# Mixture-of-experts and attention kernel: one piece per batch, small steps between block groups, tokens scattered from SBUF

**Trace summary.** The page is one execution under the profiler, slowest core; times in us unless marked ns, Lnnn a source line. Parts: engine busy times, 40 slices in busy tenths (PEclk is TensorE's granted clock), DMA queues, the critical chain, the costliest instruction groups (busy, mean ns, idle before and its releaser), DMA issues.

```text
span 1938.2 us, 28376 instructions
## 1 busy us (share of the span) xinstructions
PE 1165.6 (60%) x7656; PEld 931.4 (48%) x7656; DVE 1018.1 (53%) x2659; ACT 454.8 (23%) x889; POOL 1052.3 (54%) x1041
## 2 busy tenths in 40 slices
PE   0423326899977878744654585488997777781000
PEld 0312215777766767513342344377786666670000
DVE  1355362444447675476866765644443766542333
ACT  0322202233322222303031223133332222220000
POOL 2037777773047760175744776577503676305776
PEclk9765567999989999876876787699998999896555
DMA  9596978999889998643432444499987999783333
GB/s 394 226 349 250 382 286 275 367 383 344 267 260 337 332 312 271 205 131 97 139 111 84 147 142 149 171 358 374 365 278 253 321 337 338 240 279 122 111 106 97
DMA packets 175094, 484.17 MB, mean 250 GB/s; under 512 B 34464, under 2 KB 108640, under 8 KB 146144
## 3 DMA queue, kind: packets, MB, share of 16 engines
q1 hardware_dynamic: 124064, 322.91, 48.7%
q0 software_dynamic: 50880, 159.45, 23.9%
HBM read 249.44 MB, written 232.78 MB: 249 GB/s over the span
## 4 chain that ended last, share of the span: by engine, by line
PE 17%; issue 13%; DVE 12%; DMA 8%; POOL 7%; SPq 3%; ACT 2%; POOLq 0%; DVEq 0%; ACTq 0%
POOL gat L487 7%; DMA rows<-z_sorted 5%; DVE X L686 4%; PE bank L994 4%; PE bank L1015 3%; PE bank L1038 3%; PE bank L979 2%; SPq L347 2%; PE bank L1057 1%; DMA e_out<-eo 1%; PE bank L1088 1%; DVE bn L706 1%; DMA gat<-e_out,idx 1%; DMA wdn<-in_w_dn_dram 1%; PE bank L1074 0%
## 5 line engine op out<-in xcount | busy, mean ns | idle before, releaser
L487 POOL DMA_INDIRECT gat<-e_out,idx x512 | 532.7, 1040 | 557.2 <-issue 422.0
L472 POOL DMA_INDIRECT z_sorted<-gat,idx x512 | 509.4, 995 | 319.7 <-DVE idx L858 164.5
L994 PE MATMUL bank<-wgu,zT 128*128 x3072 | 415.6, 291 | 22.5 <-issue 17.8
L994 PEld LDWEIGHTS bank<-wgu,zT 128*128 128x128 f32 x3072 | 377.9, 201 | 89.7 <-issue 89.7
L686 DVE SCALAR_TENSOR_TENSOR X<-gat,w,X 128x256 f32<-128x256 f32 x512 | 249.5, 487 | 168.3 <-DMA gat<-e_out,idx 152.1
L1015 PE MATMUL bank<-wdn,hT 64*128 64x256 f32 x1536 | 223.1, 410 | 91.0 <-DVE hT L662 85.5
L979 PE MATMUL bank<-ident,rows 128*128 128x128 f32 x1536 | 210.3, 282 | 93.9 <-DMA rows<-z_sorted 75.7
L979 PEld LDWEIGHTS bank<-ident,rows 128*128 128x128 f32 x1536 | 180.1, 146 | 104.5 <-DMA rows<-z_sorted 55.7
L1015 PEld LDWEIGHTS bank<-wdn,hT 64*128 64x128 f32 x1536 | 136.2, 190 | 135.8 <-DVE hT L662 96.3
L679 DVE COPY eo<-bank 128x512 f32<-128x512 f32 x192 | 132.8, 692 | 130.2 <-PE bank L1015 74.8
L662 DVE COPY hT<-bank 128x256 f32<-128x256 f32 x192 | 81.1, 423 | 221.7 <-PE bank L1003 215.7
(11 more groups left out here) (143 smaller groups left out, 961.0 us busy)
## 6 DMA issues: line engine op xcount, KB each, us to landing
rows<-z_sorted SPq DMA_DIRECT2D x96, 1024.0 KB
e_out<-eo SPq DMA_DIRECT2D x96, 1024.0 KB
wdn<-in_w_dn_dram SPq DMA_DIRECT2D x768, 64.0 KB
z_sorted<-eo POOLq DMA_DIRECT2D x12, 2048.0 KB, 36.9
z_sorted<-eo SPq DMA_DIRECT2D x12, 2048.0 KB, 24.2
z_rows<-zr SPq DMA_DIRECT2D x32, 256.0 KB, 3.8
gat<-z_rows SPq DMA_DIRECT2D x8, 1024.0 KB, 5.6
wgu<-in_w_gu_dram SPq DMA_DIRECT2D x8, 1024.0 KB, 16.3
```

The lines of the kernel that those rows point to most:

```text
L472: pool.indirect_dma_start(z_sorted[n % 2], bass.IndirectOffsetOnAxis(idx[:, n % 2, j, k:k + 1], 0), gat[:, j, :], None, bounds_check=SLOTS ...
L487: pool.indirect_dma_start(gat[:, (j % 2) * TOPK + k, :], None, e_out[n % 2], bass.IndirectOffsetOnAxis(idx[:, n % 2, j, k:k + 1], 0), boun ...
L994: mm = nc.tensor.matmul(bank[GU][:, j * P:(j + 1) * P], zT[:, j, kc, :], wgu[:, kc * P:][:, bass.ds(e[j], P)], start=(kc == 0), stop=(kc = ...
```

**Old kernel.**

- time, median of 3: 1921.11 us (1916.76 to 1926.54)
- the profiled execution's own time: 1940.49 us
- its span in the trace: 1938.2 us, mean granted TensorE clock 0.813
- PE / DVE / ACT / POOL busy: 1165.6 / 1018.1 / 454.8 / 1052.3 us (60% / 53% / 23% / 54%)
- DMA moved: 484.17 MB, mean 250 GB/s
- hardware DMA queue / software (indirect) queue: 48.7% / 23.9% of 16 engines' span
- gathers (gat<-e_out) x512: 532.7 us busy, 1040 ns each
- scatters (z_sorted<-gat) x512: 509.4 us busy, 995 ns each
- gate/up matmuls x3072: 415.6 us busy, first at 306.5, last at 1747.4 us

**Computes.**

```python
x = x + 0.5 * ffn(layernorm(x))
x = x + attn(layernorm(x))
x = x + 0.5 * ffn(layernorm(x))

def attn(x):                                  # B, T, D = 4, 1024, 256
    r, k, v = sigmoid(x @ Wr.T), x @ Wk.T, x @ Wv.T
    scale = exp(pos[:, None] * log(clip(sigmoid(decay), 1e-7))[None])
    state = cumsum(k * v / clip(scale, 1e-10), axis=1) * scale
    out = r * state                           # normalised over (T, D) of a batch
    return (normed(out) * gn_weight + gn_bias) @ Wo.T

def ffn(h):                                   # E = 64 experts, I = 64, TOP_K = 8
    shared = sigmoid(h @ sg.T) * ((silu(h @ s_gate.T) * (h @ s_up.T)) @ s_down.T)
    p, idx = top_k(softmax(h @ router.T), 8)  # p then divided by its sum
    # sum over the 8 chosen experts e of p_e * ((silu(h @ g_e.T) * (h @ u_e.T)) @ d_e.T)
    return experts + shared
```

**Modification.**

- A piece is now one batch of one FFN: eight pieces of 128 blocks (64 filled, 64 for padding), 1024 blocks in all where there were 768. Each batch of the first FFN has z_sorted and e_out of its own, and the second FFN uses them again; all four z_sorted are filled with zeros at the start (67 MB, before 50).
- There is no stretch of attention and routing left: only batches 0 and 1 are routed ahead of the blocks. All other routing, attention and combining stands as small steps between the quads of pieces 0 to 7, and uses two PSUM banks (S0, S1) in turn.
- The normalised tokens of a batch stay in SBUF (zs) and are scattered from there; the trip through z_rows is gone.
- Gathers come in groups of four rows, with three buffers (before eight rows, two buffers). Output rows (eo) are buffered and stored by quads of four blocks, before by octs of eight. Down weights have two buffers, before three.
- ScalarE evicts both halves of the transposed rows (before, VectorE took one) and its queue issues the loads of rows.

```diff

-HB = 2
-HT_TILES = HB * TILES
 PAIRS = TILES // 2
-PASSES = 2 * B // HB
-BLK = HT_TILES * TOPK + E
 QB = 4
-QUADS = BLK // QB
 OB = 2 * QB
-OCTS = BLK // OB
-SLOTS = BLK * P
+PIECES = [(f, part) for f in range(2) for part in ((0,), (1,), (2,), (3,))]
+UNITS = 2 * B
+BLKS = [len(part) * TILES * TOPK + E for _, part in PIECES]
+QUADS = [n // QB for n in BLKS]
+OCTS = [n // OB for n in BLKS]
...
-def route_steps(n, h):
-    yield "ln_f", n, h
+def route_steps(u):
+    p, i = piece_of(u)
+    yield "ln_f", u
     for s in range(PAIRS + 3):
-        yield "route", n, h, s
-    yield "top", n, h
-    yield "rank", n, h
-
-
-def slot_steps(n):
-    yield "slots", n, 0
-    yield "zin", n, 0
-    yield "slots", n, 1
-    yield "zin", n, 1
-    yield "table", n
-    if n == 0:
-        yield "scale", 0
-        yield "scale", 1
-
-
-def weight_steps(n):
-    for h in range(HB):
-        for s in range(3):
-            yield "wts", n, h, s
-
-
-def spread(*lists):
-    order = [((i + 1) / (len(steps) + 1), k, step) for k, steps in enumerate(lists) for i, step in enumerate(steps)]
-    return [step for _, _, step in sorted(order, key=lambda x: x[:2])]
-
-
-def attended_half(n):
-    b = (n % 2) * HB
-    return (list(attend_steps(b)) + spread(list(attend_steps(b + 1)), list(route_steps(n, 0)))
-            + list(route_steps(n, 1)))
-
-
-def block_steps(n, tiles):
-    yield "begin", n
-    for q in range(QUADS):
-        yield "quad", n, q
-        if tiles and q >= 3 and q % 2 == 1:
-            yield tiles.pop(0)
-    yield "end", n
-    yield from tiles
+        if s < PAIRS or s >= 3:
+            yield "rt1", u, s
+        if 1 <= s < PAIRS + 2:
+            yield "rt2", u, s
+    yield "top", u
+    yield "rank", u
+    if i == len(PIECES[p][1]) - 1:
+        for k in range(i + 1):
+            yield "slots", p, k
+        yield "table", p
+    for s in range(3):
+        yield "wts", u, s
+
+
+def combine_steps(u):
+    for j in range(TILES):
+        for h in range(TOPK // GRAN):
+            yield "tile", u, j, h
+
+
+def block_steps(p, *placed):
+    due = sorted((a + (z - a) * (i + 1) / (len(steps) + 1), k, i, step)
+                 for k, (a, z, steps) in enumerate(placed) for i, step in enumerate(steps))
+    yield "begin", p
+    for q in range(QUADS[p]):
+        yield "quad", p, q
+        while due and due[0][0] < q + 1:
+            yield due.pop(0)[3]
+    yield "end", p
+    for _, _, _, step in due:
+        yield step
 
 
 def schedule():
-    for n in range(2):
-        yield from route_steps(n, 0)
-        yield from route_steps(n, 1)
-        yield from slot_steps(n)
-        yield from weight_steps(n)
-    tiles = [[("tile", n, j) for j in range(HT_TILES)] for n in range(PASSES)]
-    yield from block_steps(0, [])
-    yield from block_steps(1, tiles[0])
-    yield ("drain",)
-    yield from spread(attended_half(2), tiles[1])
-    yield from slot_steps(2)
-    yield from spread(attended_half(3), list(weight_steps(2)))
-    yield from slot_steps(3)
-    yield from weight_steps(3)
-    yield from block_steps(2, [])
-    yield from block_steps(3, tiles[2])
-    yield from tiles[3]
+    R = [list(route_steps(u)) for u in range(UNITS)]
+    A = [list(attend_steps(b)) for b in range(B)]
+    C = [list(combine_steps(u)) for u in range(UNITS)]
+    yield from R[0]
+    yield from R[1]
+    yield "scale", 0
+    yield "scale", 1
+    yield from block_steps(0, (0, 15, R[2]), (15, 31, R[3]))
+    yield from block_steps(1, (8, 28, C[0]))
+    yield from block_steps(2, (0, 12, A[0]), (2, 18, C[1]), (12, 24, R[4]), (24, 32, A[1]))
+    yield from block_steps(3, (0, 12, R[5]), (6, 22, C[2]), (22, 32, A[2]))
+    yield from block_steps(4, (0, 12, R[6]), (0, 16, C[3]), (16, 32, A[3]))
+    yield from block_steps(5, (0, 14, R[7]), (10, 26, C[4]))
+    yield from block_steps(6, (4, 22, C[5]))
+    yield from block_steps(7, (4, 22, C[6]))
+    yield from C[7]
+
+
+POOL_ORDER = "S0 S1 S2 S3 C0 C1 S4 C2 S5 C3 S6 C4 S7 C5 C6 C7".split()
 
 
...
-                    sp.wait_ge(eb_full, g - 2)
+                    sp.wait_ge(eb_full, g - 1)
                 for j in range(QB):
-                    sp.dma_start(wdn[(j % 2) * I:(j % 2 + 1) * I, g % 3, j // 2, :],
-                                 w_dn[bass.ds(e[j], 1)].rearrange("o i c -> (o i) c")).then_inc(wdn_in[g % 3], GOLD)
-
...
+
+            def store_quad(p, q):
+                g = QUAD0[p] + q
+                sp.wait_ge(ea_used, g + 1)
+                sp.wait_ge(eb_used, g + 1)
+                o, j = q // 2, QB * (q % 2)
+                dst = e_out[PIECES[p][1]][o * OB * P:(o + 1) * OB * P, :].rearrange("(p j) c -> p j c", j=OB)
+                sp.dma_start(dst[:, j:j + QB, :], eo[:, g % 2, :, :]).then_inc(eo_out[g % 2], GOLD)
...
+            sp.wait_ge(zero_set, 1)
+            for i in range(1, len(parts)):
+                for k in range(fills(i)):
+                    fill(sp, i, k)
...
+            def scatter(u):
+                p, i = piece_of(u)
+                part = PIECES[p][1]
+                if u < B:
+                    pool.wait_ge(zero_out[p], fills(p) * GOLD)
+                pool.wait_ge(idx_done, u + 1)
+                pool.wait_ge(z_done[0], (u + 1) * PAIRS)
+                for j in range(TILES):
                     for k in range(TOPK):
-                        pool.indirect_dma_start(z_sorted[n % 2], bass.IndirectOffsetOnAxis(idx[:, n % 2, j, k:k + 1], 0),
-                                                gat[:, j, :], None, bounds_check=SLOTS - 1,
-                                                oob_is_err=False).then_inc(scattered[j], GOLD)
...
+            def gather(u):
+                p, i = piece_of(u)
+                part = PIECES[p][1]
+                last = QUAD0[p] + QUADS[p]
+                for k in range(2):
+                    pool.wait_ge(eo_out[k], GOLD * last // 2)
+                for j in range(TILES):
+                    for h in range(TOPK // GRAN):
+                        g = granule(u, j, h)
+                        if g < RING:
+                            for k in range(len(parts)):
+                                pool.wait_ge(zero_out[k], fills(k) * GOLD)
+                        else:
+                            pool.wait_ge(combined, g - RING + 1)
+                        for k in range(GRAN):
+                            at = h * GRAN + k
+                            pool.indirect_dma_start(gat[:, g % RING, k, :], None, e_out[part],
+                                                    bass.IndirectOffsetOnAxis(idx[:, u % B, j, at:at + 1], 0),
+                                                    bounds_check=BLKS[p] * P - 1,
+                                                    oob_is_err=False).then_inc(gathered[g % RING], GOLD)
+
...
+            for k in range(fills(0)):
+                fill(pool, 0, k)
+            for name in POOL_ORDER:
+                (scatter if name[0] == "S" else gather)(int(name[1]))
...
             def evict_z(g):
-                act.wait_ge(za_full, g + 1)
                 if g:
                     act.wait_ge(gu_full, g)
-                nc.scalar.activation(zT[:, 0:2, :, :].rearrange("p j k t -> p (j k t)"), bank[ZA][:],
-                                     ACT.Copy).then_inc(za_used, 1)
+                for k, done, free in ((0, za_full, za_used), (1, zb_full, zb_used)):
+                    act.wait_ge(done, g + 1)
+                    nc.scalar.activation(zT[:, 2 * k:2 * k + 2, :, :].rearrange("p j k t -> p (j k t)"),
+                                         bank[(ZA, ZB)[k]][:], ACT.Copy).then_inc(free, 1)
...
             def evict_e(g):
                 act.wait_ge(ea_full, g + 1)
-                if g >= 4:
-                    act.wait_ge(eo_out[g // 2 % 2], GOLD * (g // 4))
-                else:
-                    act.wait_ge(zero_out[1], ZPARTS * GOLD)
-                b = QB * (g % 2)
-                nc.scalar.activation(eo[:, g // 2 % 2, b:b + QB - 1:2, :], bank[EA][:].rearrange("p (j c) -> p j c", j=2),
+                if g >= 2:
+                    act.wait_ge(eo_out[g % 2], GOLD * (g // 2))
+                nc.scalar.activation(eo[:, g % 2, 0:QB - 1:2, :], bank[EA][:].rearrange("p (j c) -> p j c", j=2),
                                      ACT.Copy).then_inc(ea_used, 1)
...
+                    if q % 2 == 0 and q // 2 + 2 < OCTS[p]:
+                        load_rows(p, q // 2 + 2)
...
-            def combine(n, j):
-                t = (n % 2) * HT_TILES + j
-                dve.wait_ge(gathered[j % 2], TOPK * GOLD * (n * TILES + j // 2 + 1))
-                for k in range(TOPK):
-                    ins = nc.vector.scalar_tensor_tensor(out=X[:, t, :], in0=gat[:, (j % 2) * TOPK + k, :],
-                                                         scalar=w8[:, n % 2, j, k:k + 1], in1=X[:, t, :],
+            def combine(u, j, h):
+                g = granule(u, j, h)
+                t = (u % B) * TILES + j
```

(179 more changed lines are left out.)

533 lines of the change are left out of this document (219 added, 314 removed).

**Forecast.** PE and DMA were taken as nearly full in the blocks, with about 0.9 us per quad free. 1921 + 340 + 50 - 425 + 135 - 80 - 50 = 1891, plus 15 for the output buffer: 1905 us, range 1790 to 2040.

**After the run.** Run time went up by 23.0%.

The changed kernel took 2366.56 us (median of 4, 2361.37 to 2372.48) beside 1923.82 us for the kernel before: a ratio of 1.2305, 95% interval 1.225 to 1.236. It is 443 us slower, where 1905 us was forecast.

A forecast was written before the change was run, and what follows sets the result against it.

The forecast's parts named there:

- The halved output buffer: In the blocks: a quad's store now has to land within about one quad; +15 us.
- Attention and routing inside the blocks: 227 us of PE work and some 40 of routing come back inside the blocks, half hidden: +135 us.
- More changes of piece: Eight starts of a block stretch instead of four: +50 us.
- The stretch without blocks: The middle stretch (805 to 1230), which does attention and routing, goes: -425 us.
- 64 more quads at 5.3 us: 128 blocks for each of eight pieces make 256 quads, 64 more than before: +340 us.
- The first block earlier by 50 us: Start: one batch's scatters, not two, -80; more fills (67 MB instead of 50) stand ahead; counted -50 us.
- The tail shorter by 80 us: The last 178 us, without matmul, halve to 64 gathers, about 90 us: -80 us.
- The strongest way to the other side: Mixing hides nothing, attention's waits stop the quads: none of 270 us hidden, 5.5 us quads, about 2080 us; slower 0.41.
- The sentence that the DMA share leaves room: In the blocks: a DMA share of 0.92 of the block time with a third more blocks still fits.

**Why the prediction was wrong.**

The forecast was 1905 us (1790 to 2040), a little faster than before; the kernel took 2366.6 us, 443 us more than before. The main cause: two rings of buffers were made smaller together (output rows from four quads to two, down weights from three quads to two), and the store of each output came a quad too late. With the stores issued one step earlier and nothing else changed, the kernel took 2163.5 instead of 2366.6 us, 203 of the 443 us. Taking 32 of the 128 blocks of each piece away on top of that, so that the kernel has as many blocks as before, brought 2163.5 down to 1942.7 us, another 221: that is the price of one batch for each piece, with its own 64 blocks of padding. What is left over the kernel before is some 16 us. So everything the change gained, the stretch without blocks, the tail and the earlier start, was used up: in that last kernel the quads inside the pieces took 1487 us, where 955 before, and the changes of piece 142 us, where 38.

The padding was in the forecast, at more than it cost. Two terms of its sum failed, by about the same amount: the output buffer, counted at 15 us, cost 203, and the steps of attention and routing mixed in between the quads, counted at 135 us, cost 330 to 343.

Term by term:

- The halved output buffer was counted at 15 us. It was seen that a store would have to land within one quad, but it was priced as a small wait, from a row in which a store of twice the size took 11.7 us. This step failed. The wait was 490 us on VectorE, and 203 us of the time. The size of the buffer alone costs little: in the kernel before, with three weight buffers, it added 44 us (one run, 1972.0 beside 1928.0). The two weight buffers, which the prediction left out altogether, make SyncE wait for the down projection one quad back before it loads weights, and the store stands behind those loads in SyncE's order. With a third weight buffer alone the kernel took 2188.6 us; with a third output buffer alone 2163.4.
- Attention and routing inside the blocks were counted at 135 us, half of some 267 us of PE work. They cost about 330 us in the changed kernel over the pace of the plain pieces, those that carry only combining, and 343 with the earlier stores. The step that failed: busy time was taken as the thing to hide. By themselves four attentions and six routings last about 521 us in this structure, with PE busy for half of a typical stretch; they are chains of short steps, and every engine takes them in program order with the quad's own steps. Mixing did hide a good part, since with all of them between the pieces the kernel took 2602.2 us (one run; some 50 us of it came from scatters that moved behind the later routing, not from the lack of mixing); it was the amount before hiding that was too small: 521 us, of which about 190 were hidden, and not 267 with half of them hidden.
- More changes of piece were counted at 50 us, beside the price of the quads. From the last silu of a piece to the first of the next there were seven steps of 19.7 us on average, where there had been two of 19.2 outside the long stretch: 100 us more in all, and some 75 of them over the 5.1 us of an ordinary quad. Each change drains the quad pipeline and starts it anew: in the last one PE was busy for 7.9 of the 16.4 us from 2061.7 to 2078.1.
- The stretch without blocks, -425: it was 444 from silu to silu, with one change of piece in it. Right.
- 64 more quads at 5.3 us, +340: right as a pace once the stores are early (5.0 to 5.5 us in plain pieces). As a price it is an upper bound, since taking them away again gave only 221 us, 48 of them from the earlier start that a smaller zero fill (50 MB, not 67) allowed.
- The first block earlier by 50 us: it was 46. This was 80 for half the scatters less 30 for the larger fill; with the fill at 50 MB, as before, the first block came 94 us earlier, and the larger fill took 48 back. Both parts were too small, and that they cancelled was luck. The tail shorter by 80 us: it was 90, right.
- The strongest way to the other side was named as mixing that hides nothing, at 2080 us. Its mechanism was partly right and partly not (about 190 us were hidden), and it had no late store in it; the time ended beyond it, and beyond the range.
- The sentence that the DMA share leaves room was right and misleading: the share was 0.67 in the blocks. But that is an average. In a plain quad the share was 0.67 and 0.70 while the evictions, the combining and the weight loads went on, and 0.99 (351 GB/s) in the 7.3 us in which the awaited store was under way. The room lay where nothing had been issued yet; the store, issued late, met full DMA engines.

The Trainium skill, "DMA: Bandwidth & Descriptors", section "Issuing engines are not separate DMA queues", says that issuing from several engines only saves the sequencer's time to start a transfer, usually small beside the transfer. For one transfer this case agrees: SyncE spent 0.53 us on a store that was under way for 7.3 us. Four weight loads, though, held SyncE for 2.5 to 2.9 us in a quad of 4 to 7 us, and the wait ahead of them cost more: with a third weight buffer the same loads still stood before the store, SyncE's waits for the down projection fell from 839 to 452 us, and 178 of the 203 us came back.

The Trainium skill, "Perfetto Trace Analysis", in the note that opens it, calls matmul busy time a bad measure of how close a kernel is to its limit, because matmuls are pipelined. No run here shows that reason; what the runs show is another one: the 4.4 us of PE busy time in a quad of the kernel before said nothing of how much more the quad could take.

**What to carry to other kernels.**

For each ring, write down after which event its transfer is issued, what stands before it in the issuing engine's order, and which event must not come before it lands; two rings that are each harmless can set the pace when one's wait stands ahead of the other's issue. Look up what work that is mixed into a pipeline takes when it runs alone: that length is what has to be hidden (here 521 us, of which some 190 were), and the busy time of the fullest engine (267 us) is too small a start. A mean share of busy DMA engines does not say whether they are free at the moment when a transfer is issued. When pieces get smaller, count the padding that each one brings: here it cost 221 us, half of the 444 us of the stretch that the smaller pieces let one remove.

**What the runs showed of the hardware.**

A store of 512 KB to DRAM freed its buffer 7.3 us after its issue while gathers ran (issued at 1964.54, eviction at 1971.81) and 3.0 us after it in a stretch without gathers (2060.36 and 2063.34). The difference went with how full the DMA engines were while the store was under way: the share was 0.99 at 351 GB/s for the first, and 0.78 at 299 GB/s for the second. Worked out from the trace for the 132 stores that a VectorE eviction waited for, by the DMA share while each was under way: 11 with a share under 0.6 took 3.0 us (median), 49 with a share over 0.95 took 6.3 us.

Over a whole piece the late stores left the DMA engines less full, and not more. The seventh piece with late stores,

```profile
1868.00:2060.00 192.00, 147.14 (x1045) 126.78 (x1043) 71.68 (x155) 60.21 (x123) 81.22 (x81) 0.88 0.76 256
```

and with the stores one step earlier:

```profile
1716.00:1888.00 172.00, 137.37 (x1046) 118.66 (x1043) 72.84 (x156) 63.60 (x124) 88.00 (x87) 0.93 0.88 294
```

(The columns are PE, its weight loads, VectorE, ScalarE and GpSimd busy, then the granted clock, the DMA share and GB/s.)

TensorE's granted clock moved with the waits: 0.88 of 2.4 GHz in that piece with late stores, 0.93 with early ones. In one quad with late stores PE was busy for 1.43 of 4.0 us (1957.60 to 1961.60), and the granted clock of the next 2.9 us was 0.50, the lower of its two levels: the 16 gate/up matmuls took 3.61 us, and those of the next quad, in a stretch at 0.98, took 2.05 us. PE's busy time in the blocks was 1473 us with late stores and 1401 us with early ones, for the same matmuls.
